# State-space units of a whole sequence, a pipelined time mix, and three decision trees walked in one stage

## The diff under test

State space: a unit is one state of one whole sequence (1,024 columns), so 32 units take the place of 64, and no scan continues another. The B and C products of a unit, two each, fill two PSUM banks that are used again for the next unit, where before two banks were used in turn for units of one bank. VectorE no longer takes the maximum of |h|: ScalarE squares h and sums it into `peaks`, and the guard compares that sum with 9,990. Time mix: the blend is put into two scaled copies of the three weights, applied to the tokens and to the tokens one back, summed in PSUM; PSUM and several buffers are doubled, TensorE projects up to two quarters ahead, and the first operand of the sums is the exponential. Trees: the three are scored and walked in one stage and turned to 96 rows (32 per tree) at once; the bias is compared instead of added by a product; operations of one level don't wait for each other.

The diff, cut to its core (removed lines are left out where the kernel above shows them):

```diff
+SUM_LIMIT = 0.999 * H_LIMIT * H_LIMIT
...
+    units = [(s, b) for s in range(STATES) for b in range(B)]
+    halves = T // QW
     with ExitStack() as ctx:
         M = Memory(nc, ctx)
+        decay = M.sb(f"{name}_decay", [P, 3, T])
+        raw = M.sb(f"{name}_raw", [P, 2, T])
+        drive = M.sb(f"{name}_drive", [P, 2, T])
+        h = M.sb(f"{name}_h", [P, 3, T])
+        hc = M.sb(f"{name}_hc", [P, 2, T])
+        squares = M.sb(f"{name}_squares", [P, T])
         peaks = M.sb(f"{name}_peaks", [P, len(units)])
+        b_ps = M.ps(f"{name}_b_ps", [P, halves, QW])
+        c_ps = M.ps(f"{name}_c_ps", [P, halves, QW])
         y_ps = M.ps(f"{name}_y_ps", [P, QUARTERS, QW])
...
+                def spread(ps, weight, b):
+                    for j in range(halves):
+                        ins = pe.matmul(ps[:, j], weight.to_broadcast([P, P]),
+                                        xn[:, cols(b * halves + j, QW)], start=True, stop=True)
+                    return ins
                 def input_product(u):
+                    s, b = units[u]
+                    if u >= 1:
+                        pe.wait_ge(S.b_read, u)
+                    spread(b_ps, w.wb[:, s:s + 1], b).then_inc(S.b_ready, 1)
                 def output_product(u):
+                    s, b = units[u]
+                    if u >= 1:
+                        pe.wait_ge(S.hc_ready, u)
+                    spread(c_ps, w.wc[:, s:s + 1], b).then_inc(S.c_ready, 1)
                 def add_state(u):
+                    s, b = units[u]
                     pe.wait_ge(S.hc_ready, u + 1)
+                    for j in range(halves):
+                        ins = pe.matmul(y_ps[:, b * halves + j], K.ident[:], hc[:, u % 2, cols(j, QW)],
+                                        start=(s == 0), stop=(s == STATES - 1))
+                    ins.then_inc(S.y_added, 1)
                 input_product(0)
+                for u in range(len(units) + 1):
                     if u + 1 < len(units):
                         input_product(u + 1)
                     if u < len(units):
                         output_product(u)
+                    if u >= 1:
+                        add_state(u - 1)
...
+                def measure(u):
+                    act.wait_ge(S.state_ready, u + 1)
+                    if u >= 1:
+                        act.wait_ge(S.peak_read, u)
+                    act.activation(squares[:], h[:, u % 3], ACT.Square, accum_out=peaks[:, u:u + 1]) \
+                        .then_inc(S.peak_read, 1)
+                for u, (s, b) in enumerate(units):
                     if u >= 3:
                         act.wait_ge(S.state_ready, u - 2)
+                    act.activation(decay[:, u % 3], delta[:, cols(b, T)], ACT.Exp,
                                    scale=w.a[:, s:s + 1]).then_inc(S.decay_ready, 1)
+                    if u >= 1:
+                        measure(u - 1)
+                measure(len(units) - 1)
+                act.wait_ge(S.peak_read, len(units))
...
                     pool.wait_ge(S.clipped, u + 1)
                     if u >= 2:
                         pool.wait_ge(S.state_ready, u - 1)
-                    pool.tensor_tensor(drive[:, u % 2], raw[:, u % 2], xn[:, cols(q, QW)], ALU.mult) \
+                    pool.tensor_tensor(drive[:, u % 2], raw[:, u % 2], xn[:, cols(b, T)], ALU.mult) \
                         .then_inc(S.drive_ready, 1)
...
-                    s, q = units[u]
+                    s, b = units[u]
                     dve.wait_ge(S.b_ready, u + 1)
                     if u >= 2:
                         dve.wait_ge(S.drive_ready, u - 1)
-                    chain(dve.scalar_tensor_tensor(out=raw[:, u % 2], in0=b_ps[:, u % 2],
-                                                   scalar=w.bb[:, s:s + 1], in1=delta[:, cols(q, QW)],
-                                                   op0=ALU.add, op1=ALU.mult))
+                    dve.scalar_tensor_tensor(out=raw[:, u % 2], in0=whole(b_ps), scalar=w.bb[:, s:s + 1],
+                                             in1=delta[:, cols(b, T)], op0=ALU.add, op1=ALU.mult) \
+                        .then_inc(S.b_read, 1)
+                    dve.wait_ge(S.b_read, u + 1)
                     dve.tensor_scalar(raw[:, u % 2], raw[:, u % 2], 2.0, -2.0, ALU.min, ALU.max) \
                         .then_inc(S.clipped, 1)
...
-                    s, q = units[u]
-                    initial = 0.0 if q % per_seq == 0 else h[:, (u - 1) % 3, QW - 1:QW]
                     dve.wait_ge(S.drive_ready, u + 1)
                     dve.wait_ge(S.decay_ready, u + 1)
                     if u >= 3:
                         dve.wait_ge(S.peak_read, u - 2)
-                    dve.tensor_tensor_scan(h[:, u % 3], decay[:, u % 3], drive[:, u % 2], initial,
+                    dve.tensor_tensor_scan(h[:, u % 3], decay[:, u % 3], drive[:, u % 2], 0.0,
                                            ALU.mult, ALU.add).then_inc(S.state_ready, 1)
...
+                    with dve.Fori(1, T) as t:
...
                 def output(u):
+                    s, b = units[u]
                     dve.wait_ge(S.state_ready, u + 1)
                     dve.wait_ge(S.c_ready, u + 1)
+                    if u >= 2:
+                        dve.wait_ge(S.y_added, u - 1)
+                    dve.scalar_tensor_tensor(out=hc[:, u % 2], in0=whole(c_ps), scalar=w.bc[:, s:s + 1],
+                                             in1=h[:, u % 3], op0=ALU.add, op1=ALU.mult) \
+                        .then_inc(S.hc_ready, 1)
...
-                chain(dve.tensor_scalar(within[:, 1:2], within[:, 0:1], H_LIMIT, None, ALU.is_le))
+                chain(dve.tensor_scalar(within[:, 1:2], within[:, 0:1], SUM_LIMIT, None, ALU.is_le))
...
+        w_now = M.sb("b2a_w_now", [P, 3, P])
+        w_ahead = M.sb("b2a_w_ahead", [P, 3, P])
         lam = M.sb("b2a_lam", [P, QW])
+        kc = M.sb("b2a_kc", [P, 2, QW])
         kv = M.sb("b2a_kv", [P, QW])
+        sr = M.sb("b2a_sr", [P, 2, QW])
         sums = M.sb("b2a_sums", [P, 2, 1 + QW])
         den = M.sb("b2a_den", [P, QW])
+        out = M.sb("b2a_out", [P, 2, QW])
+        kvr_ps = M.ps("b2a_kvr_ps", [P, 2, 3, QW])
+        o_ps = M.ps("b2a_o_ps", [P, 2, QW])
+        per_seq = T // QW
+        with stage(nc, "decayed", "mixed", "projected", "powered", "opened", "kc_clamped", "kv_ready",
+                   "out_ready", "o_ready", "stored", "dve_chain", "act_chain") as (block, S):
...
                     act.wait_ge(S.kc_clamped, q + 1)
+                    act.activation(kc[:, q % 2], kc[:, q % 2], ACT.Exp).then_inc(S.powered, 1)
+                    if q >= 2:
+                        act.wait_ge(S.out_ready, q - 1)
+                    act.activation(sr[:, q % 2], kvr_ps[:, q % 2, 2], ACT.Sigmoid).then_inc(S.opened, 1)
             @block.tensor
             def _(pe):
+                def project(q):
+                    ahead = 1 if q % per_seq == 0 else 0
+                    if q >= 2:
+                        pe.wait_ge(S.kv_ready, q - 1)
+                        pe.wait_ge(S.opened, q - 1)
+                    for i in range(3):
+                        pe.matmul(kvr_ps[:, q % 2, i], w_now[:, i], xn[:, cols(q, QW)], start=True,
+                                  stop=False)
+                        ins = pe.matmul(kvr_ps[:, q % 2, i, ahead:], w_ahead[:, i],
+                                        xn[:, q * QW + ahead - 1:(q + 1) * QW - 1], start=False, stop=True)
+                    ins.then_inc(S.projected, 1)
+                def output(q):
+                    pe.wait_ge(S.out_ready, q + 1)
+                    if q >= 2:
+                        pe.wait_ge(S.stored, q - 1)
+                    pe.matmul(o_ps[:, q % 2], w[:, 3], out[:, q % 2], start=True, stop=True) \
+                        .then_inc(S.o_ready, 1)
+                pe.wait_ge(S.mixed, 6)
+                project(0)
+                project(1)
                 for q in range(QUARTERS):
+                    if q + 2 < QUARTERS:
+                        project(q + 2)
+                    output(q)
             @block.vector
             def _(dve):
                 chain = Chain(dve, S.dve_chain)
+                def clamp(q):
                     dve.wait_ge(S.projected, q + 1)
+                    if q >= 2:
+                        dve.wait_ge(S.kv_ready, q - 1)
+                    dve.tensor_scalar(kc[:, q % 2], kvr_ps[:, q % 2, 0], K_CLAMP, None, ALU.min) \
                         .then_inc(S.kc_clamped, 1)
+                def first_sum(q, i):
+                    if q % per_seq == 0:
+                        return dve.memset(sums[:, i, 0:1], 0.0)
+                    return dve.tensor_copy(sums[:, i, 0:1], sums[:, i, QW:QW + 1])
+                def weigh(q):
+                    power = kc[:, q % 2]
+                    dve.wait_ge(S.powered, q + 1)
+                    dve.tensor_tensor(kv[:], power, kvr_ps[:, q % 2, 1], ALU.mult).then_inc(S.kv_ready, 1)
```

(151 more changed lines are left out.)

77 lines of the change are left out of this document (3 added, 74 removed).

## The program it belongs to

```python
# block 0: state space, 16 states per feature, stepped over the sequence
bar_A = jnp.exp(jnp.minimum(d_t[:, :, None] * A, 2.0))
bar_B = jnp.clip(d_t[:, :, None] * B_t[:, None, :], -2.0, 2.0)
h = jnp.clip(bar_A * h + bar_B * x_t[:, :, None], -100.0, 100.0)
y = jnp.sum(h * C_t[:, None, :], axis=-1) + x_t * D_param
...
# block 2: time mix. Keys, values and gates are projections of a blend of each
# token with the one before it (x * mix + prev * (1 - mix)); exp(min(k, 60)) and
# its product with v are summed with a decay, divided, gated by sigmoid, projected.
...
# block 3: three networks (q, k, v), each with a decision tree of depth 4
for _ in range(DEPTH):
    score = jnp.einsum('nd,nd->n', xf, node_w[cur]) + node_b[cur]
    cur = 2 * cur + 1 + (score >= 0).astype(jnp.int32)
sel = jax.nn.one_hot(cur - N_NODES, N_LEAVES)
hidden = jax.nn.relu(jnp.einsum('nd,ldh->lnh', xf, w1) + b1[:, None, :]) * sel.T[:, :, None]
out = jnp.einsum('lnh,lho->no', hidden, w2) + sel @ b2
```

## Baseline

| What | Value |
|---|---|
| Time, median of 3 (range) | 4413.27 us (4411.63 to 4413.48) |
| Profiled execution, its own time | 4417.82 us |
| Its span in the profile | 4415.9 us |
| TensorE / VectorE / ScalarE / GpSimd busy | 3848.7 / 2820.5 / 2279.4 / 1361.4 us |
| Granted TensorE clock, whole span | 0.926 |
| Granted clock, 78 to 317 us (state space) / 1612 to 1732 us (time mix) / 4108 to 4142 us (second tree) | 0.92 / 0.59 / 0.51 |

### Profiler output for the unedited kernel

How to read it: one execution, slowest core, us unless ns; L and a number is a source line. 1 busy time by engine, 2 the same in 40 slices (tenths; PEclk the granted TensorE clock), 3 DMA queues, 4 the chain that set the end, 5 groups by cost and what they waited for, 6 DMA issues and landing times. The chain is left out here.

```text
span 4415.9 us, 101377 instructions
## 1 busy us (share of the span) xinstructions
PE 3848.7 (87%) x41169; PEld 2051.4 (46%) x41169; DVE 2820.5 (64%) x5118; ACT 2279.4 (52%) x4217; POOL 1361.4 (31%) x645
## 2 busy tenths in 40 slices
PE   6769789989859973999999999898999879998998
PEld 3234332333334431666566666666666632334435
DVE  6963446776743346877787777777878656672235
ACT  2213136777723322766666676667666625552222
POOL 3520001111100002666565666666666400000000
PEclk9979778999979986999999999999999979998889
DMA  1000016666611000232322322323222210000000
GB/s 48 1 1 0 0 54 210 201 203 200 211 44 38 0 0 18 71 91 61 88 61 58 95 60 60 89 59 92 60 59 60 50 47 1 1 1 1 0 0 10
DMA packets 157444, 265.33 MB, mean 60 GB/s; under 512 B 34099, under 2 KB 69269, under 8 KB 154541
## 3 DMA queue, kind: packets, MB, share of 16 engines
q1 hardware_dynamic: 156706, 258.59, 20.1%
q10 hardware_dynamic: 268, 0.19, 0.0%
HBM read 89.97 MB, written 68.16 MB: 36 GB/s over the span
## 5 line engine op out<-in xcount | busy, mean ns | idle before, releaser
L2099 POOL TENSOR_TENSOR b2f_norm<-b2f_norm,b2f_minus_half 128x16 f32<-128x16 f32 x192 | 554.9, 2909 | 275.9 <-DVE b2f_norm L2440 275.9
L2089 POOL TENSOR_TENSOR b2f_q<-b2f_q,b2f_q_part 128x1024 f32<-128x1024 f32 x96 | 228.1, 2376 | 900.7 <-DVE b2f_q_part L2430 900.7
L1548 ACT ACTIVATE b1a_weights<-b1a_b_ps 128x512 f32<-128x512 f32 x512 | 277.2, 596 | 40.2 <-PE b1a_b_ps L1471 38.4
L1661 DVE TENSOR_REDUCE b1a_tops<-b1a_a_ps 128x1 f32<-128x512 f32 (+3 forms) x512 | 244.3, 501 | 42.4 <-PE b1a_a_ps L1427 40.8
L1640 DVE TENSOR_REDUCE b3a_tops<-b3a_a_ps 128x1 f32<-128x512 f32 (+3 forms) x384 | 194.4, 551 | 107.2 <-PE b3a_a_ps L1427 104.6
L2439 DVE TENSOR_REDUCE b2f_norm<-xn 128x16 f32<-128x1024 f32 x192 | 234.2, 1220 | 12.4 <-ACT xn L2323 5.2
L2382 ACT ACTIVATE b2f_v_rows<-b2f_q_ps 128x1024 f32<-128x1024 f32 x96 | 98.3, 1024 | 274.4 <-DMA b2f_values<-b2f_v_rows 164.7
L2332 ACT ACTIVATE b2f_prob<-b2f_odd_ps,b2f_bias,b2f_norm 128x64 f32<-128x64 f32 x768 | 232.7, 447 | 12.8 <-DVE b2f_bias L2456 11.7
L1360 POOL TENSOR_SCALAR b1a_k_op<-b1a_k_op,b1a_extra 128x1024 bf16<-128x1024 bf16 x32 | 90.6, 2843 | 480.1 <-ACT b1a_k_op L1569 480.1
L2332 ACT ACTIVATE b2f_prob<-b2f_even_ps,b2f_bias,b2f_norm 128x64 f32<-128x64 f32 x768 | 232.6, 451 | 2.3 <-DVE b2f_bias L2456 2.3
L2092 POOL TENSOR_TENSOR b2f_k<-b2f_k,b2f_k_part 128x1024 f32<-128x1024 f32 x96 | 227.5, 2370 | 1.0 <-DVE b2f_k_part L2430 1.0
(11 more groups left out here) (515 smaller groups left out, 8767.3 us busy)
## 6 DMA issues: line engine op xcount, KB each, us to landing
b2f_values<-b2f_v_rows SPq DMA_DIRECT2D x1534, 64.0 KB, 2.0
position_scratch<-b1a_e_sb SPq DMA_DIRECT2D x128, 512.0 KB, 3.0
b1a_band<-position_scratch SPq DMA_DIRECT2D x128, 384.0 KB, 3.8
b2f_wqkv<-in_b2f_wqkv SPq DMA_DIRECT2D x6, 1536.0 KB, 6.6
b2f_turn<-in_c_rotary SPq DMA_DIRECT2D x6, 1024.0 KB, 8.3
b2f_wo<-in_b2f_wo SPq DMA_DIRECT2D x6, 512.0 KB, 9.4
b1f_up<-in_b1f_up SPq DMA_DIRECT2D x1, 2304.0 KB
b1f_down<-in_b1f_down SPq DMA_DIRECT2D x1, 2304.0 KB
```

Source lines behind the costliest of these rows:

```text
L1548: act.activation(weights[:, s % P_RING, c, lo:QW], b_room(s, c)[:, lo:QW], ACT.Exp).then_inc(S.exps_ready, 1)
L1661: ins = dve.tensor_reduce(out, src, AX_X, ALU.max)
L2089: pool.tensor_tensor(G.q[:, g % 2], G.q[:, g % 2], G.q_part[:], ALU.add) \
L2099: pool.tensor_tensor(part, part, G.minus_half[:, 0:HEADS], ALU.pow) \
```

## A guess before measuring

Three stages, each a chain of its own between barriers, were to save separately, with VectorE bounding the state space: 4413 - 53 (state space) - 39 (time mix) - 45 (trees) = 4276 us, range 4258 to 4300.

## Measured

The kernel now needs 3.5% less time.

| | before | after |
|---|---|---|
| Time, median of four executions (range) | 4413.38 us (4411.63 to 4415.87) | 4260.57 us (4250.59 to 4270.46) |
| Ratio, 95% interval | | 0.9653 (0.963 to 0.9677) |
| Profiled execution | 4417.82 us | 4270.46 us |

The account below looks back on a forecast made before the run.

Parts of the forecast that it names:

- three separate stages: State space, time mix and trees: each a chain of its own between barriers, so savings of 53, 39 and 45 us add.
- State space, forecast 53 us: State space: VectorE bounds it; 64 x 3.65 = 234 us becomes 32 x 5.6 = 179, with a longer fill.
- The forecast's four operations: State space, VectorE: two PSUM reads about 1.2 us each, clip 0.6, scan 2.3; a pitch of 5.4 us per double unit.
- TensorE's six products: State space: one product every 0.86 us, so six need 5.2 us, following the release of the C banks.
- the wait on the single banks: State space risk: any such wait, or TensorE's slow clock, pushes the pitch towards 6.4 us, costing up to 26 us.
- GpSimd and ScalarE fit below the pitch: State space: GpSimd at 2 x 2.13 us and ScalarE's two passes of some 1.2 us fit below 5.6 us.
- Time mix, forecast 39 us: Time mix: a quarter falls from 25 us to VectorE's own 11.5, the head grows; 106 us becomes about 67.
- the head: Time mix start: grows, because two projections of six products are awaited, partly at the slow clock.
- Trees, forecast 45 us: Trees: three times 28.4 us plus some 1.5 us of barrier each, 90 us, becomes 45 at once.
- the price of a score product: Trees: 48 score products at 0.53 us each, 26 us.
- Levels, turns and copies: Trees walked at once: 7 us for levels and 10 us for turning and copies.
- The guard's slower branch: State-space guard: if a channel's sum of squares exceeds 9,990, the stepwise walk runs, about 10,000 us; strongest way to end slower.

## Looking back

### Why the prediction was right, and two of its terms too small

- **That three separate stages save and their savings add: right.** With each part alone the kernel took 4362.7, 4367.3 and 4359.4 us against 4410.6, and in the traces each stage had the length it has in the whole change within 1 us. This is the main cause of the measured 153 us (4413.4 to 4260.6): about 50 from the state space, 45 from the time mix, 55 from the trees. The medians of the three parts sum to 142 us; the missing 10 are within what untouched layers differed by between traces.
- **State space, forecast 53 us by a pitch of 5.6 us for 1,024 columns in place of twice 3.65: right, measured 50 and 5.56.** The pitch is the time from the start of one unit to the next. VectorE bounds the stage before; after, it is VectorE with TensorE almost level. The peak's reduction moved to ScalarE is the larger part: alone, with units of 512 columns, it took the pitch from 3.63 to 3.07 us and the stage down by 37 us. Wide units alone, with the peak on VectorE, took 19 us off by halving the number of operations, each with a fixed part (a factor of 512 columns 0.74 us, of 1,024 columns 1.28). Together they give 50. The forecast's four operations (1.2, 0.6, 2.3, 1.2) sum to 5.3 us and not to the 5.4 written; they took 1.28, 0.69, 2.28 and 1.28, and follow each other in 5.45. TensorE's six products took 5.4 us and not 5.2; the wait on the single banks, named as a risk of up to 26 us, cost some 3.5. The pitch saved 56 us, but the stage's start and end around the 31 periods took 6 us longer in sum, where the forecast left 1.4. The granted clock was 0.99 in the stage before (44 to 276 us) and 0.98 after; the 0.92 in the table before is of 78 to 317 us, which reaches past the stage.
- **GpSimd and ScalarE fit below the pitch: right.** A drive product takes 4.28 us of 5.56; the two ScalarE passes take 1.06 and 1.13 us plus 0.19 to read the sum.
- **Time mix, forecast 39 us: the mechanism right, the term mis-sized, measured 45.** A quarter takes 11.1 to 11.8 us, as forecast 11.5. The step that missed is the head: two projections were expected partly at the slow clock, but the granted clock read 1.00 from 1572 to 1584 us, just after the layer norm's products, and the twelve products took 10.6 us. The stage took 60 us and not 67. VectorE's waits for projections, for ScalarE and for output products fell from 39.5 us in sum (20.4, 10.4, 8.7) to 10.4; the mixing operations that went were 16 us. These shares are read from the traces; no run took projecting ahead and mixing in the weights apart.
- **Trees, forecast 45 us: the term mis-sized, measured 55.** The step that missed most is the price of a score product: 0.53 us was read from products that alternate with one-row bias products at a granted clock of 0.50. Without those a product followed the last after 0.43 us at the same clock, and after 0.22 us in the first 2 us, where the clock still read 1.00, so the 48 took 18.8 us, not 26. With the bias product kept in the joint walk, 96 products took 51.0 us, and the stage was 24 us shorter than before in place of 55. Levels, turns and copies took 13 us, not 17; why was not tried. The other way went the time before: 28.4 us of the second tree was taken for all three, and the first and third took 26.8 and 26.2.
- **The guard's slower branch: did not run.** The traces show the scan alone, so the largest sum of squares stayed within 9,990. Its price was also summed wrong: 32 x 1,023 x 3 operations at 0.06 us are 5,900 us, not 10,000.

The total fell at the lower end of the range since the time mix gave 6 us and the trees 10 us more than forecast, and the state space 3 less. The spread of 20 us between executions after the change isn't explained by it; untouched layers of block 2 differed by 13 us between traces.

### What to carry to other kernels

In a stage bound by one engine, price a change by that engine's pitch between the same instruction of two units, before and after; here that forecast 5.6 and gave 5.56 us. Look first for work that an idle engine can do in another form (a maximum against a limit as a sum of squares), then for wider units. Widening can bring another engine level: here TensorE's six products took 5.4 us of 5.56, so check when each bank is released. And read a gain of 20 or 30 us in 4,400 from the stage in the trace: untouched layers differed by 13 us between executions.

A product that only adds a bias cost as much here as the real one, both being narrow: compare with the bias, or add it on the engine that reads the result.

### What the runs showed of the hardware that was not expected

**A one-row product costs what a 128-row product costs, and alternating them costs more.** In the joint walk with the bias kept, products of 16 columns took 378 ns (one row) and 381 ns (128 rows) a record. One after another at a granted clock of 0.50, a product followed the last after 0.54 us (the second tree before: 4123.83, 4124.36, 4124.90, 4125.44), and without the one-row products after 0.43 us (16 in 6.8 us). The Trainium skill, page "TensorE: Matmul & The Clock Gate", section "Why this matters for your kernels", says of a single product that 32 rows take the time of 128; the 378 and 381 ns agree, for one row. Why alternating adds 0.11 us was not tried; the two of a pair also add into one place in PSUM, where the lone products don't.

**GpSimd's product and VectorE's scan hold each other up, and the second to start pays.** Of 32 drive products of 1,024 columns the first, with VectorE idle, took 2.34 us and the others 4.28. That is 1.94 us more; one of them began at 203.10 us, and the scan beside it, begun at 202.94, ended at 205.22, an overlap of 2.12 us. With units of 512 columns the overlap was 1.05 us (200.81 to 201.86) and the product took 2.12 us, against 1.26 for the first of the stage. The Trainium skill, page "SBUF — State Buffer", section "Who interferes with whom", says that a VectorE instruction with two inputs in SBUF contends with a GpSimd instruction that reads SBUF; the trace agrees. In these pairs the scan began first, by 0.16 us, and lost nothing that shows: 1.22 us for 512 and 2.28 us for 1,024 columns. Once, with the peak on ScalarE and units of 512 columns, the product began first, by 0.01 us. Then the product took 1.26 us, and the scan 2.33:

```profile
64.44 1.26 POOL L594 TENSOR_TENSOR b0s_drive<-b0s_raw,xn 128x512 f32<-128x512 f32 x1 [0.91 <-DVE b0s_raw L609]
64.45 2.33 DVE L619 TENSOR_TENSOR_SCAN b0s_h<-b0s_decay,b0s_drive 128x512 f32<-128x512 f32 x1
```

That period of the kernel took 4.33 us in place of 3.10.
